# Attention and mixture block: mixes turned by VectorE for the second bias, no query features in the first chunk, half a sum of the tail by GpSimd

## What was changed

C_3 is turned by VectorE's 32x32 block transpose of the last 32 of a token's 36 mixes (`turn_mix`), so TensorE's transpose and ScalarE's copy go. b2 is stored four times, 32 rows each, the first 20 rows of each zero, and the product is four 32x32 tiles on the diagonal. Chunk 0 computes no query features. The low part of the value and key weights is split: VectorE does 512 columns, GpSimd 768. In the tail, ScalarE loads its Gelu table ahead of two groups of products, one of these goes back to the order of before, and half of the sum of chunk 14 is done by GpSimd in five steps.

```diff
@@ sb
-        b2_sb = sb("b2_sb", [NE, D])
+        b2_sb = sb("b2_sb", [P, D])
-        cT = sb("cT", [NE, P])
+        mixT = sb("mixT", [P, 32])
@@ sync
                 sp.wait_ge(wkv_ready, 2)
+                sp.wait_ge(wkv_rest_ready, 1)
                 sp.dma_start(w_raw[:], w1T).then_inc(in_w1, 16)
@@ tensor
                 def query_rest(n):
-                    pe.wait_ge(qf_ready, 2 * n + 2)
+                    pe.wait_ge(qf_ready, 2 * n)
                 def scores(n):
-                    pe.wait_ge(qx_ready, n + 1)
+                    if n:
+                        pe.wait_ge(qx_ready, n)
+                    else:
+                        wait_qk(n)
                 def turn(c):
                     pe.wait_ge(h_ready, c + 1)
-                    pe.wait_ge(mix_ready, c + 1)
-                    nc.tensor.transpose(FB[:, 2 * P:3 * P], hh[:], ident)
-                    nc.tensor.transpose(FB[0:NE, 3 * P:4 * P], mix_all[:, c, 2, :], ident).then_inc(turned, 1)
...
+                    if c == LAST:
+                        pe.wait_ge(b2_ready, LAST + 1)
                     nc.tensor.transpose(FB[:, 2 * P:3 * P], hh[:], ident).then_inc(turned, 1)
                 def bias2(c):
...
-                        pe.wait_ge(last_mix_took, 1)
-                    nc.tensor.matmul(FB[:, 0:D], cT[:], b2_sb[:], start=True, stop=True).then_inc(b2_done, 1)
+                        pe.wait_ge(b2_ready, LAST)
+                    pe.wait_ge(mixt_ready, c + 1)
+                    for i in range(4):
+                        rows = slice(32 * i, 32 * i + 32)
+                        mm = nc.tensor.matmul(FB[rows, 0:D], mixT[rows, :], b2_sb[rows, :], start=True, stop=True,
+                                              skip_group_check=True)
+                    mm.then_inc(b2_done, 1)
                 keep_steady(FB, 512)
-                keep_steady(FB, 512)
+                keep_steady(FB, 256)
                 for u in range(4):
                     project_first(u, abcd[:, u])
-                query_features(0)
+                scores(0)
                 keep_steady(FB, 512)
                 keep_steady(FB, 256)
-                query_rest(0)
-                keep_steady(FB, 256)
-                scores(0)
                 values(0, 0)
+                pe.wait_ge(wkv_rest_ready, 1)
                 values(0, 1)
                 keys(0)
-                keep_steady(FB, 256)
...
                 second(f, 0)
-                turn_last_mix()
+                pe.wait_ge(z_ready, NCH)
                 keep_steady(A, 512, xT_all)
                 bias2(g)
                 keep_steady(A, 512, xT_all)
-                turn_last_hidden()
+                turn(g)
                 keep_steady(A, 512, xT_all)
-                pe.wait_ge(prod2_a, f + 2)
+                pe.wait_ge(prod2_a, f + 1)
                 second(g, 2)
-                pe.wait_ge(prod2_v, 2 * f + 1)
+                pe.wait_ge(prod2_v, 2 * f + 2)
                 second(g, 1)
@@ scalar
                     last = nc.scalar.activation(hT_hi[:], FB[:, 2 * P:3 * P], ACT.Copy)
-                    if c < LAST:
-                        last = nc.scalar.activation(cT[:], FB[0:NE, 3 * P:4 * P], ACT.Copy)
...
-                query_squares(0)
-                rest_squares(0)
                 score_squares(0, 0)
+                score_squares(0, 1)
                 act.wait_ge(init_g, N_INIT_G)
                 take_values(0, 0)
-                score_squares(0, 1)
                 take_values(0, 1)
...
                 routing_exp(g)
+                load_table(ACT.Gelu)
+                first_products(g)
                 second_products(f)
-                first_products(g)
-                second_products(f, 0)
-                take_last_mix()
-                load_table(ACT.Gelu)
                 gelu(g)
@@ vector
+                def turn_mix(c):
+                    dve.wait_ge(mix_ready, c + 1)
+                    if c:
+                        dve.wait_ge(b2_done, c)
+                    nc.vector.transpose(mixT[:], mix_all[:, c].rearrange("p r e -> p (r e)")[:, NR * NE - 32:NR * NE])\
+                      .then_inc(mixt_ready, 1)
@@ chunk
                     if k:
+                        turn_mix(c)
                         first_mult(c, 1)
                         first_sum(c)
@@ start
-                nc.vector.tensor_tensor(wkv_lo[:], wkv_sb, wkv_hi[:], ALU.subtract).then_inc(wkv_ready, 1)
+                nc.vector.tensor_tensor(wkv_lo[:, 0:512], wkv_sb[:, 0:512], wkv_hi[:, 0:512], ALU.subtract).then_inc(wkv_ready, 1)
@@ tail
                 first_sum(f)
+                turn_mix(f)
                 add_residual(g)
...
                 first_mult(g, 0)
+                turn_mix(g)
                 first_mult(g, 1)
                 first_sum(g)
                 add_bias2(g)
+                second_mult(f, 0)
+                hidden_low(g)
                 second_sum(f, 0)
-                hidden_low(g)
-                second_sum(f, 1)
+                second_mult(g, 1)
                 output_stats(f)
-                second_mult(g, 1)
                 second_mult(g, 0)
                 second_sum(g)
@@ gpsimd
+                def half_second_sum(c):
+                    pool.wait_ge(prod2_v, 2 * c + 2)
+                    pool.wait_ge(prod2_a, c + 1)
+                    pool.wait_ge(b2_ready, c + 1)
+                    cols = slice(D // 2, D)
+                    even, odd = prod2[:, :, cols, 0], prod2[:, :, cols, 1]
+                    step(nc.gpsimd.tensor_tensor(even, even, odd, ALU.add))
+                    step(nc.gpsimd.tensor_tensor(prod2[:, 0:3, cols, 0], prod2[:, 0:3, cols, 0], prod2[:, 3:6, cols, 0], ALU.add))
+                    step(nc.gpsimd.tensor_tensor(prod2[:, 0, cols, 0], prod2[:, 0, cols, 0], prod2[:, 1, cols, 0], ALU.add))
+                    step(nc.gpsimd.tensor_tensor(prod2[:, 2, cols, 0], prod2[:, 2, cols, 0], prod2[:, 6, cols, 0], ALU.add))
+                    nc.gpsimd.tensor_tensor(x1_all[:, c, cols], prod2[:, 0, cols, 0], prod2[:, 2, cols, 0], ALU.add).then_inc(y_ready, 1)
@@ start
+                pool.wait_ge(wkv_ready, 1)
+                nc.gpsimd.tensor_tensor(wkv_lo[:, 512:], wkv_sb[:, 512:], wkv_hi[:, 512:], ALU.subtract).then_inc(wkv_rest_ready, 1)
@@ tail
                 output_deviation(f - 1)
+                half_second_sum(f)
                 output_deviation(f)
@@ kernel
-        "b2": np.ascontiguousarray(a["ffn_b2"]),
+        "b2": np.tile(np.pad(a["ffn_b2"], ((32 - NE, 0), (0, 0))), (4, 1)),
```

More of the change, by code:

```diff
@@ L187, in block_kernel @@
         pool_step, table_ready = sem("pool_step"), sem("table_ready")
-        steady_ready = sem("steady_ready")
-        last_mix_turned, last_mix_took, last_o_ready = sem("last_mix_turned"), sem("last_mix_took"), sem("last_o_ready")
+        steady_ready, wkv_rest_ready = sem("steady_ready"), sem("wkv_rest_ready")
+        last_y_ready, half_sum = sem("last_y_ready"), sem("half_sum_ready")
+        mixt_ready, last_o_ready = sem("mix_turned_ready"), sem("last_o_ready")
         wqk_ready, x_unit_ready = sem("wqk_parts_ready"), sem("x_unit_parts_ready")
@@ L287, in query_features @@
                         pe.wait_ge(parts_ready, 2 * (n - IN_PARTS + 1))
-                    if n == 0:
+                    if n == 1:
                         pe.wait_ge(in_cst, 16)
@@ L376, in attend @@
                         pe.wait_ge(yn_ready, 2 * k + 1)
-                    pe.wait_ge(qf_ready, 2 * k + d + 1)
+                    if k:
+                        pe.wait_ge(qf_ready, 2 * k + d - 1)
                     pe.wait_ge(at_ready, 2 * k + d + 1)
@@ L395, in attend @@
                             pe.wait_ge(dl_ready, k)
-                        pe.wait_ge(qx_ready, k + 1)
+                        pe.wait_ge(qx_ready, k)
                         for g in (2 * d, 2 * d + 1):
@@ L437, in turn_y @@
                     if u == 0:
-                        pe.wait_ge(qf_ready, 2 * min(k + 1, LAST) + 1)
+                        pe.wait_ge(qf_ready, 2 * min(k + 1, LAST) - 1)
                     if k == 0:
@@ L667, in query_squares @@
                 def query_squares(n):
-                    act.wait_ge(qf_done, n + 1)
+                    act.wait_ge(qf_done, n)
                     for p in range(2):
@@ L675, in rest_squares @@
                 def rest_squares(n):
-                    act.wait_ge(qx_done, n + 1)
+                    act.wait_ge(qx_done, n)
                     nc.scalar.activation(qx[:], abcd[:, :, 0:P], ACT.Square, bias=rest_bias).then_inc(qx_ready, 1)
@@ L748, in take_hidden @@
                         act.wait_ge(l2_done, NU * c)
-                        act.wait_ge(b2_done, c)
-                    last = nc.scalar.activation(hT_hi[:], FB[:, 2 * P:3 * P], ACT.Copy)
-                    if c < LAST:
-                        last = nc.scalar.activation(cT[:], FB[0:NE, 3 * P:4 * P], ACT.Copy)
[L753 to L759, removed]
```

(18 more changed lines are left out.)

## The computation

```
x = hidden_states                                  # 1 x 2048 x 128
q, k = x @ Wq, x @ Wk  (16 heads of 16);  v = x @ Wv  (16 heads of 64)
qf, kf = taylor_exp(q), taylor_exp(k)              # [1, q/2, vec(q q^T)/(sqrt2*4)]
A = tril(qf kf^T);  y = A v;  z = 1 / (qf . cumsum(kf) + 1e-12)
x1 = layernorm(x + (y * z) @ Wo)
for r in 1..3: C_r = top-3 softmax of (x1 @ P_w.T) @ U_r.T          # 12 experts
h  = gelu(sum_e C_1[:, e] * (x1 @ W1[e].T))
y2 = sum_e C_2[:, e] * (h @ W2[e].T) + C_3 @ b2
out = layernorm(x1 + y2)
```

## Where the time went without the edit

| what | value |
|---|---|
| time, median of 3 runs | 377.43 us (376.34 to 378.77) |
| the profiled execution, its time and its span | 377.63 us, 375.7 us |
| busy: TensorE, VectorE, ScalarE, GpSimd | 95%, 70%, 70%, 48% |
| 0 to 15.3 us: busy TensorE, VectorE, ScalarE, GpSimd | 12.35, 4.48, 6.59, 2.97 us |
| 45 to 343 us: the same | 294.74, 220.28, 221.84, 148.33 us |
| 343 to 376 us: the same | 23.74, 23.95, 15.86, 6.12 us |
| waits of TensorE from 42 to 343 us | 1.4 us in 5 waits, for the masked scores (L915) |

### Profiler output for the unedited kernel

How to read it: one execution, slowest core, us unless ns; L and a number is a source line. 1 busy time by engine, 2 the same in 40 slices (tenths; PEclk the granted TensorE clock), 3 DMA queues, 4 the chain that set the end, 5 groups by cost and what they waited for, 6 DMA issues and landing times.

```text
span 375.7 us, 13583 instructions
## 1 busy us (share of the span) xinstructions
PE 357.9 (95%) x5659; PEld 282.3 (75%) x5659; DVE 263.8 (70%) x664; ACT 263.9 (70%) x536; POOL 181.8 (48%) x278
## 2 busy tenths in 40 slices
PE   8889999999999999999999999999999999999882
PEld 4556878877887887788788778878877787878651
DVE  2445467776877777687777768776767877775886
ACT  2677567877877787777878777777867776776382
POOL 3199716771734646363464716346462725511121
PEclk9999999999999999999999999999999999999998
DMA  7820000000000000000000000000000000000000
GB/s 240 251 86 0 4 3 3 3 9 2 10 3 10 2 3 9 3 9 3 9 3 4 10 2 9 2 10 3 3 9 3 9 2 10 3 10 2 2 1 22
DMA packets 5412, 7.30 MB, mean 19 GB/s; under 512 B 668, under 2 KB 4200, under 8 KB 5352
## 3 DMA queue, kind: packets, MB, share of 16 engines
q1 hardware_dynamic: 5208, 6.35, 5.3%
q10 hardware_dynamic: 144, 0.09, 0.1%
HBM read 5.39 MB, written 1.05 MB: 17 GB/s over the span
## 4 chain that ended last, share of the span: by engine, by line
PE 87%; DVE 8%; issue 2%; ACT 2%; POOLq 0%; POOL 0%; DVEq 0%; ACTq 0%
PE ef L388 9%; PE abcd L343 8%; PE ef L391 8%; PE s L414 7%; PE abcd L345 7%; PE abcd L344 7%; PE ef L453 5%; PE ef L400 5%; DVE hsum L1009 3%; PE ef L343 3%; DVE at L915 2%; PE abcd L430 2%; PE abcd L306 2%; PE abcd L334 2%; PE abcd L320 2%
## 5 line engine op out<-in xcount | busy, mean ns | idle before, releaser
L1217 POOL TENSOR_TENSOR kf<-k 128x1088 f32<-128x1088 f32 x30 | 66.6, 2243 | 11.2 <-ACT k L783 10.9
L391 PE MATMUL ef<-v,at 128*64 128x66 f32 x1024 | 60.3, 222 | 0.2 <-issue 0.2
L388 PE MATMUL ef<-st,qf 128*64 128x66 f32 x960 | 59.0, 224 | 1.4
L391 PEld LDWEIGHTS ef<-v,at 128*64 128x64 f32 x1024 | 53.8, 137 | 1.3 <-issue 1.3
L388 PEld LDWEIGHTS ef<-st,qf 128*64 128x64 f32 x960 | 51.8, 137 | 4.0 <-issue 2.8
L671 ACT ACTIVATE qf<-abcd,cst 128x1024 f32<-128x1024 f32 x32 | 33.9, 1111 | 21.7 <-PE abcd L306 18.7
L915 DVE SCALAR_TENSOR_TENSOR at<-abcd,cst 128x1024 f32<-128x1024 f32 x32 | 37.6, 1215 | 8.6 <-ACT abcd L684 8.6
L991 DVE TENSOR_TENSOR prod<-ef,mix_all 128x512 f32<-128x512 f32 x28 | 19.4, 692 | 33.5 <-PE ef L345 33.5
L722 ACT ACT_TABLE_LOAD x32 | 41.1, 1283 | 1.7 <-PEq L1354 1.2
L684 ACT ACTIVATE abcd<-abcd,cst 128x1024 f32<-128x1024 f32 x32 | 33.6, 1085 | 10.5 <-PE abcd L334 8.4
L414 PEld LDWEIGHTS s<-v,kf 128*64 128x64 f32 x840 | 28.1, 137 | 9.7 <-issue 7.8
(11 more groups left out here) (212 smaller groups left out, 901.1 us busy)
## 6 DMA issues: line engine op xcount, KB each, us to landing
out<-x_all SPq DMA_DIRECT2D x16, 64.0 KB, 1.5
xT_all<-xT SPq DMA_DIRECT2D x1, 960.0 KB, 8.5
w_raw<-w1T SPq DMA_DIRECT2D x1, 768.0 KB, 4.2
w_raw<-w2T SPq DMA_DIRECT2D x1, 768.0 KB, 11.6
w_raw<-wkv SPq DMA_DIRECT2D x1, 640.0 KB, 6.6
wo_sb<-wo SPq DMA_DIRECT2D x1, 512.0 KB, 9.5
wqk_sb<-wqk SPq DMA_DIRECT2D x1, 256.0 KB, 2.9
cst<-consts SPq DMA_DIRECT2D x1, 128.0 KB, 3.5
```

What stands on the lines that cost most here:

```text
L388: nc.tensor.matmul(ef[half, p, c:c + VW], qf[k % 2][:, h, half], st[:, h, :], start=first, stop=False, skip_group_check=True)
L391: mm = nc.tensor.matmul(ef[half, p, c:c + VW], at[:, h, half], v1[:, h, :], start=first and not k, stop=True, skip_group_check=True)
L1217: nc.gpsimd.tensor_tensor(out4, here, ahead, ALU.mult).then_inc(kp_ready, 1)
```

## Timing with the edit

The kernel now needs 1.5% less time.

The changed kernel takes 371.8 us (370.78 to 371.81, 4 runs) against 377.47 us (376.34 to 378.77, 4 runs) of the kernel before: ratio 0.9847, 95% interval 0.9826 to 0.9869. The profiled execution took 370.78 us and has a span of 369.0 us, against 377.63 and 375.7 us before. So the two spans differ by 6.7 us and the medians by 5.7 us. The profiles further on suggest where the extra microsecond comes from: the load of the value and key weights landed early in the one profile, and the start of the other was a late one.

A forecast was written before the change was run, and what follows sets the result against it. The prediction took TensorE to bound the steady chunks and a serial chain the start; 3.4 (start) + 1.5 (steady chunks) + 0.1 (tail) - 0.2 = 4.8 us won, to 372.6 us, between 370.8 and 375.4.

The forecast's parts named there:

- The start: Chunk 0 without query features: scores near 7.3 us, 5 us earlier; first attention near 12.7 us, 3.4 us earlier.
- GpSimd's 768 columns: Start, GpSimd's part of the weight split: at 1.28 us for 512 columns, forecast to end near 11.4 us.
- The steady chunks: TensorE-bound stretch: one transpose per chunk, 0.11 us, leaves the chain; 1.5 us won over 14 chunks.
- The bias product: Steady chunks, 0.41 us on the chain: as four diagonal tiles still 128 columns in two passes, so no gain.
- VectorE's new transpose: Steady chunks: VectorE gains a small block transpose; at most 0.3 us charged, as TensorE waited for VectorE only 1.4 us.
- The tail: After the steady chunks: table load off the chain, hidden features 0.5 us sooner, VectorE about 0.5 us; counted 0.1 us won.
- The way to the other side: Whole kernel: TensorE longer at lower speed, GpSimd late, four tiles serial at 14 x 0.6 us, together 382 us; slower 0.04.

## Review

### Why the prediction was right

**The main cause** is the serial chain at the start. Before, chunk 0 computed query features that meet a state of zeros: a product, two squarings of 1.06 us, a second product, another squaring, and only then the scores, so the first attention started at 16.1 us. Without them it starts 4.6 us after the value and key weights have landed. The kernel before with the changed start alone took 374.2 against 377.42 us: 3.2 of the 5.7 us won. With the turned mixes in both kernels and the old tail the start gave 3.0 us by the medians (372.06 against 375.04) and 2.4 us by their ratios to the kernel before. The rest is the turned mixes, 1.9 us by the traces, and the tail, 0.2 us; the sum of 5.3 us is within the spread of the 5.7. The whole times alone would not put the start first, since their intervals overlap: 1.3 to 3.5 us for the start, 1.8 to 3.7 us for the turned mixes alone (2.4 by the medians). The profiles (in us) put it first in the changed kernel, with 4.5 of the 6.7 us between the spans:

| profiled execution | value weights landed | first attention | to the route of chunk 14 | from there to the last scaling |
|---|---|---|---|---|
| before | 8.68 | 16.08 | 327.18 | 30.10 |
| before, load one place later | 10.31 | 15.56 | 327.25 | 30.08 |
| before with the changed start alone | 8.61 | 13.25 | 327.04 | 31.71 |
| before with the turned mixes alone | 7.8 | 15.21 | 325.31 | 30.10 |
| changed, old tail | 7.82 | 12.46 | 325.42 | 30.08 |
| changed, low part by VectorE alone | 7.54 | 11.99 | 325.21 | 29.87 |
| changed | 6.95 | 11.58 | 325.22 | 29.87 |
| changed, load one place later | 9.75 | 14.39 | 325.32 | 29.90 |

(In the first two rows the landing is the start of the operation that it released. The 31.71 us hold 1.6 us of lower clock; see the last section.) The first attention hangs on the landing in the five kernels with the changed start and not in the other three; the middle stretch falls into one group of 327.0 to 327.3 us with TensorE's transpose and one of 325.2 to 325.4 us without it.

**The start: 3.4 us forecast.** The mechanism was right: the scores could start some 5 us sooner (5.9 measured), and the split of the weights would then take the chain over and keep part of it. What was left out is that this makes the start hang on a load. The forecast took its landing as a fixed 8.68 us. In three profiles of kernels with the new start and the split, and the order of issues unchanged, it landed at 6.95, 7.82 and 8.61 us, and the first attention followed it by 4.63 to 4.64 us each time, which is 2.8 to 4.5 us sooner than the 16.08 us of before. That 16.08 is itself a late one: in it the first eight projection products took 1.92 us, against 1.43 us in the profile with the later load, and the kernels with the squarings started at 15.21 to 16.08 us, so the smallest gain is nearer 2.0 us. With the load put one place later in the queue, the kernel before lost nothing (377.35 against 377.42 us) and the changed kernel 3.5 us; its profiled execution lost 2.94 us for a landing 2.8 us later, and the slower ones had a lower granted clock besides (0.984 to 0.986 against 0.996).

One term was also mis-sized: GpSimd's 768 columns were scaled to 1.9 us from a row of 1.28 us for 512 and took 2.34 us, so that for a landing at 8.6 us the gain is 2.8 and not 3.4 us. With VectorE doing all 1280 columns alone, the first attention came 0.2 us closer to the landing and the kernel took 371.42 us; the split is no part of the gain. That the forecast of 3.4 us lay in the middle is in part luck: the load was taken to land later than it did in any of the five profiles with that order of issues in which its landing shows, and GpSimd's part as 0.4 us too short, and these two errors pull opposite ways.

The shorter warm-up was not tried alone. The changed kernel's chain comes from the load and does not pass it; in the kernel before, which started its projections only after the warm-up, it might have given up to 0.9 us by itself (an estimate from the projections' start at 4.16 instead of 5.01 us).

**The steady chunks: 1.5 us forecast, 0.2 to 0.3 us off for VectorE; 1.9 to 2.0 us measured.** The removed transpose was on TensorE's chain and took its 0.11 us per chunk off it. Two small terms were off and nearly cancel. The bias product (four diagonal tiles) was given no gain, since it streams the same 128 columns in two passes; it fell from 0.41 to 0.35 us, 0.06 x 14 = 0.8 us more. The Trainium skill, "TensorE: Matmul & The Clock Gate", in the section "Why this matters for your kernels", says that products on different row groups run concurrently and that one with K = 32 takes the time of one with K = 128. The trace agrees on the first: eight instructions of 128 columns each, in four tiles, took no longer than two did; no run here compares K = 32 with K = 128. The other term is VectorE's new transpose, charged at most 0.3 us. TensorE's waits for the masked scores rose from 1.4 to 2.0 us, 0.6 us, in all five kernels with the turned mixes and in none of the other three, but the transpose is not what delays them. It takes 0.19 us in a place where VectorE afterwards still stands idle for 1.48 us, and from VectorE's next multiplication to TensorE's restart behind the masks it takes 4.79 us in both kernels (333.10 to 337.89 us before, 326.69 to 331.48 after). TensorE's transpose of the mixes stood inside that stretch. In the five chunks where TensorE waits there for VectorE, taking 0.11 us of work from TensorE only makes it wait 0.11 to 0.13 us longer. So 14 x 0.17 - 0.6 = 1.8 us, beside 1.96 us measured between the first attention and the route of chunk 14.

**The tail: 0.1 us forecast, 0.2 us measured.** As the prediction had it, the early table load brought the last hidden features forward, by 0.67 us where 0.5 was forecast (their first product at 359.64 against 366.77 us, when the tail began 6.46 us sooner), and the statistics of chunk 14, moved between VectorE's last two multiplications by the mixes, took 0.5 us back. They can go no sooner, since GpSimd's five steps for half a sum, from 359.01 to 362.02 us, end just then. With the old tail put back the kernel took 372.06 against 371.8 us.

**The way to the other side** (382 us) did not come: the four tiles did not run one after another, since their product took 0.35 us, and a shorter warm-up cost nothing that can be seen, as the scores' 1.15 us was the same in both profiles. Its price was also put too low by its own words: four times the product's 0.41 us would be 1.2 us more per chunk, 17 us in all, and not 14 x 0.6.

What stays open is where the load landed in the executions that were not profiled. The three others of the changed kernel took 371.8 us, 1 us more than the profiled one with its early landing of 6.95, which a landing near 8 us would explain: the changed kernel with the old tail, worth 0.2 us, took 372.07 us in an execution where the load landed at 7.82. For those three it was not seen.

### What to carry to other kernels

When a serial chain is cut out of a start, ask what ends last behind it, and when a load does, put its landing into the range, not into the sum as a number: the changed kernel follows that load microsecond for microsecond. Work on an identically zero operand is worth looking for in the first step of any scan. And work taken off the bound engine is won only where that engine does not already wait for another just behind it: in five of the 14 chunks the removed 0.11 us came back as waiting, 0.6 of 2.4 us.

### What the runs showed of the hardware

- **The same load with the same issue order lands at different times**: 640 KB issued at 2.08 or 2.09 us landed at 6.95, 7.54, 7.8, 7.82 and 8.61 us in five profiles, and released VectorE at 8.68 us in that of before.
- **A wider subtraction was dearer per column on GpSimd.** GpSimd took 2.34 us for 768 columns, 3.0 ns a column, while VectorE did the other part and the mask; elsewhere 1.27 us for 512, 2.5 ns a column. VectorE took 0.69 us for 512 beside GpSimd and 1.49 us for 1280 by itself, 1.35 against 1.16 ns a column. VectorE's mask is not the reason: beside it (25.49 to 27.84 us in the changed kernel) GpSimd's 512 columns took 1.28 us. The Trainium skill, "GPSIMD Engine Reference", in its table of specifications, says that the two engines share their SBUF interfaces and contend when VectorE reads two inputs there. The direction agrees for VectorE's subtraction, which ran beside GpSimd's for 0.6 us; no run here separates this from the widths.
- **TensorE's clock can fall in the tail for one execution.** With the start alone, the stretch from 355.4 to 359.0 us was granted 0.54 of full speed, the 1.2 GHz level for most of it, after 3.4 us in which TensorE had been busy 2.35 us, and the products of 512 columns advanced by 0.43 instead of 0.23 us. In the kernel before with the later load the same work came after as thin a stretch, and the clock stayed at the full 2.4 GHz. The first to the last of these windows (us, then busy time of each engine, granted clock, DMA), with the start alone:

```profile
352.00:355.40 3.40, 2.35 (x10) 1.27 (x11) 2.69 (x8) 1.34 (x6) 0.76 (x2) 0.99 0.00 0
355.40:359.00 3.60, 3.60 (x11) 2.81 (x11) 2.01 (x14) 2.63 (x7) 1.29 (x4) 0.54 0.01 2
```

and before with the later load:

```profile
354.50:357.90 3.40, 2.34 (x10) 1.26 (x11) 2.69 (x8) 1.33 (x6) 0.76 (x2) 1.00 0.00 0
357.90:361.50 3.60, 3.60 (x17) 2.96 (x17) 3.18 (x18) 3.31 (x10) 2.01 (x7) 1.00 0.01 2
```

From the route of chunk 15 to the end of the second products before the table load that cost 1.6 us (6.18 against 4.58 us), which is the size of the step between the lower and the upper times of the kernel before (376.4 to 377.7 and 378.6 to 379.2 us). That the upper times come from this was not shown.
